# First attention of a four-layer network: a new order of the key blocks, a third ring bank, and values projected by group

### What does this kernel compute?

```python
q = (x @ Wq.T + bq).reshape(b, l, h, hd).transpose(0, 2, 1, 3)
k = (x @ Wk.T + bk).reshape(b, l, h, hd).transpose(0, 2, 1, 3)
v = (x @ Wv.T + bv).reshape(b, l, h, hd).transpose(0, 2, 1, 3)
scores = jnp.einsum('bhqd,bhkd->bhqk', q, k) / math.sqrt(hd)
scores = jnp.where(causal, scores, -jnp.inf)
att = jax.nn.softmax(scores, axis=-1)
out = jnp.einsum('bhqk,bhkd->bhqd', att, v)
return out.transpose(0, 2, 1, 3).reshape(b, l, d) @ Wo.T + bo
```

### What was edited?

The key blocks of a head are taken in the order 0, 7, 1, 6, 2, 5, 3, 4, for the scores, the exponentials, the value products and the row maxima alike. The high part is made by ACT at even positions (blocks 0 to 3) and by DVE at odd ones (4 to 7), the low part by DVE at positions 1 and 3 (blocks 7 and 6) and by POOL otherwise, so each engine has the same blocks as before. Wide scores use two banks of `W`, narrow ones a third, and the fourth becomes the third ring bank. There are four slots for `p`, each as wide as its own two blocks need, so an exponential waits for the low part four steps earlier. Values are projected transposed, a group of eight heads at a time, two steps of projection and eight transposes for a group; three of the four groups are done between the heads. DVE's copies of the probabilities to the high part become a maximum of the operand with itself. The output bias is added to `x` by POOL instead of DVE, and the turn of the second half of the input stands between the first projections.

```diff
-ACT_HI, POOL_LO = 4, 6
+KEYS = (0, 7, 1, 6, 2, 5, 3, 4)
+P_BLOCKS = (8, 3, 7, 4)
+DVE_LO = (1, 3)
...
-    for t in range(3):
-        yield "v", t
+    for half in range(2):
+        yield "proj", 0, 2, half
     for n in range(-2, H1 + 1):
-        for j in range(TT):
-            yield from ring_at(n, j)
-
-
-def ring_at(n, j):
+        for p in range(TT):
+            yield from ring_at(n, p)
+
+
+def ring_at(n, p):
 
     if n + 2 < H1:
-        for b in range(j // HT + 1):
-            yield "row", n + 2, j, b
-    if n == -2 and j < TT - 3:
-        yield "v", j + 3
-    if j == 2 and 0 <= n + 1 < H1:
+        for b in range(KEYS[p] // HT + 1):
+            yield "row", n + 2, KEYS[p], b
+    if p == 2 and 0 <= n + 1 < H1:
         yield "x", n + 1
-    if n >= 0 and n % 8 == 4 and n // 8 < 3 and j in PROJ_AT:
-        which, half = divmod(PROJ_AT.index(j), 2)
-        yield "proj", n // 8 + 1, which, half
-    if j == 6 and set_before(n) is not None:
+    g, at = (n + 4) // 8, (n + 4) % 8
+    if (n, p) in ((-2, 1), (-2, 2)):
+        yield "vt", 0, p - 1
+    if 1 <= g < KT and at == 0 and p in PROJ_AT:
+        which, half = divmod(PROJ_AT.index(p), 2)
+        yield "proj", g, which, half
+    if 1 <= g < KT and at == 1 and p in (3, 5):
+        yield "proj", g, 2, p // 4
+    if 1 <= g < KT and at == 2 and p in (3, 5):
+        yield "vt", g, p // 4
+    if p == 6 and set_before(n) is not None:
...
-            m.p = [a(f"p{i}", [P, T]) for i in range(3)]
+            m.p = [a(f"p{i}", [P, n * P]) for i, n in enumerate(P_BLOCKS)]
+            m.p_hi = [a(f"p_hi{i}", [P, n * P], F32R) for i, n in enumerate(P_BLOCKS)]
+            low = a.at
...
-        return Y[:, 2 + RING[key] % 2, :]
+        return (Y[:, 2, :], Y[:, 3, :], W[:, 3, :])[RING[key] % 3]
...
-        if j < ACT_HI:
-            eng.wait_ge(sem("a1_hi_act"), h * ACT_HI + j + 1)
+        h, p = divmod(s, TT)
+        eng.wait_ge(sem(f"a1_hi_{('act', 'dve')[p % 2]}"), h * HT + p // 2 + 1)
+
+    def wait_lo(eng, s):
+
+        h, p = divmod(s, TT)
+        before = sum(q in DVE_LO for q in range(p))
+        if p in DVE_LO:
+            eng.wait_ge(sem("a1_lo_dve"), h * len(DVE_LO) + before + 1)
         else:
-            eng.wait_ge(sem("a1_hi_dve"), h * (TT - ACT_HI) + j - ACT_HI + 1)
-
-    def wait_lo(eng, s):
-
-        h, j = divmod(s, TT)
-        if j < POOL_LO:
-            eng.wait_ge(sem("a1_lo_pool"), h * POOL_LO + j + 1)
-        else:
-            eng.wait_ge(sem("a1_lo_dve"), h * (TT - POOL_LO) + j - POOL_LO + 1)
-
-    def att1_cols(j):
-        return slice(0, T - j * P)
+            eng.wait_ge(sem("a1_lo_pool"), h * (TT - len(DVE_LO)) + p - before + 1)
+
+    def att1_cols(s):
+        return slice(0, T - KEYS[s % TT] * P)
+
+    def att1_scores(s):
+
+        j = KEYS[s % TT]
+        if j < HT:
+            return W[:, 0:2, :].rearrange("p b c -> p (b c)")[:, j * P:T]
+        return W[:, 2, (j - HT) * P:HALF]
...
+                b = m.bias_o[:, :].rearrange("p (one d) -> p one d", one=1).broadcast_to((P, TT, D))
+                pool.wait_ge(sem("turn_in"), (c.ts[1] + 1) * HT)
+                pool.wait_ge(sem("aux"), c.aux)
+                nc.gpsimd.tensor_tensor(x[:, :, :], x[:, :, :], b, ALU.add).then_inc(sem("a1_x_biased"), 1)
+                pool.wait_ge(sem("a1_x_biased"), 1)
...
                 def exponent(s):
-                    j = s % TT
-                    if s >= 3:
-
-                        wait_lo(act, s - 3)
+                    if s >= 4:
+
+                        wait_lo(act, s - 4)
                     act.wait_ge(sem("a1_st"), s + 1)
-                    src = W[:, 2 * (s % 2):2 * (s % 2) + 2, :].rearrange("p b c -> p (b c)")[:, j * P:T]
-                    nc.scalar.activation(m.p[s % 3][:, att1_cols(j)], src, ACT.Exp, scale=HD1 ** -0.5).then_inc(sem("a1_exp"), 1)
+                    nc.scalar.activation(m.p[s % 4][:, att1_cols(s)], att1_scores(s), ACT.Exp, scale=HD1 ** -0.5).then_inc(sem("a1_exp"), 1)
 
                 def hi(s):
-                    j = s % TT
                     if s >= 4:
 
                         act.wait_ge(sem("a1_pv"), s - 3)
                     act.wait_ge(sem("a1_exp"), s + 1)
-                    w = att1_cols(j)
-                    nc.scalar.activation(m.p_hi[j % 4][:, w], m.p[s % 3][:, w], ACT.Copy).then_inc(sem("a1_hi_act"), 1)
+                    w = att1_cols(s)
+                    nc.scalar.activation(m.p_hi[s % 4][:, w], m.p[s % 4][:, w], ACT.Copy).then_inc(sem("a1_hi_act"), 1)
...
-                def values(t):
-                    key = ("v", t)
+                def values(g, half):
+                    key = ("vt", g, half)
                     ring_full(dve, key)
-                    nc.vector.tensor_tensor(m.vo[:, t, :], ring_bank(key), m.bias_v, ALU.add).then_inc(ring_freed(key), 1)
+                    nc.vector.tensor_copy(m.vo[:, half * HT:(half + 1) * HT, g * P:(g + 1) * P],
+                                          ring_bank(key).rearrange("p (t c) -> p t c", c=P)).then_inc(ring_freed(key), 1)
...
-                    nc.vector.tensor_copy(m.p_hi[j % 4][:, w], m.p[s % 3][:, w]).then_inc(sem("a1_hi_dve"), 1)
+                    w = att1_cols(s)
+                    p = m.p[s % 4][:, w]
+                    nc.vector.tensor_tensor(m.p_hi[s % 4][:, w], p, p, ALU.max).then_inc(sem("a1_hi_dve"), 1)
 
...
-                    if RING[key] >= 2:
-                        pe.wait_ge(ring_freed(key), RING[key] // 2)
-                    return ring_bank(key), sem(f"a1_ring_full{RING[key] % 2}")
+                    if RING[key] >= 3:
+                        pe.wait_ge(ring_freed(key), RING[key] // 3)
+                    return ring_bank(key), sem(f"a1_ring_full{RING[key] % 3}")
...
-                def values(t):
-                    if t == 0:
-                        for unit in range(2, 2 + KT):
-                            weights_ready(unit)
-                    bank, full = ring(("v", t))
-                    for k in range(KT):
-                        ins = mm3(bank, *xt(t // HT, k, *blk(t % HT)), *weights(2 + k), k == 0, k == KT - 1)
+                def turn_values(g, half):
+                    ring_done(pe, ("proj", g, 2, half))
+                    bank, full = ring(("vt", g, half))
+                    for t in range(HT):
+                        ins = nc.tensor.transpose(bank[:, t * P:(t + 1) * P], m.vt[:, half * HALF + t * P:half * HALF + (t + 1) * P], ident[:, :])
                     ins.then_inc(full, 1)
...
-                    first, key = 2 * (s % 2), m.k[h // 2 % 3][:, j * P:(j + 1) * P]
+                    key = m.k[h // 2 % 3][:, j * P:(j + 1) * P]
                     for half in (1, 0) if j < HT else (1,):
                         lo, hi = max(j * P, half * HALF), (half + 1) * HALF
-                        nc.tensor.matmul(W[:, first + half, lo - half * HALF:HALF], key, m.q[h % 4][:, lo:hi], start=True, stop=half != j // HT)
+                        bank = W[:, half if j < HT else 2, :]
+                        nc.tensor.matmul(bank[:, lo - half * HALF:HALF], key, m.q[h % 4][:, lo:hi], start=True, stop=half != j // HT)
...
+                for which in range(2):
+                    project(0, which, 0)
+                turn(c.ts[1])
+                turned_out(c.ts[1])
+                for which in range(2):
+                    project(0, which, 1)
                 for half in range(2):
-                    for which in range(2):
-                        project(0, which, half)
-                for t in range(3):
-                    values(t)
+                    project(0, 2, half)
                 release(("proj", 0, 1, 1), "a")
```

More of the change, by code:

```diff
@@ L352, in build @@
             at = a.at
-            m.p = [a(f"p{i}", [P, T]) for i in range(3)]
+            m.p = [a(f"p{i}", [P, n * P]) for i, n in enumerate(P_BLOCKS)]
+            m.p_hi = [a(f"p_hi{i}", [P, n * P], F32R) for i, n in enumerate(P_BLOCKS)]
+            low = a.at
+            m.p_lo = [a(f"p_lo{i}", [P, n * P], F32R) for i, n in enumerate(P_BLOCKS)]
             end, a.at = a.at, at
[L355 to L358, removed]
+            m.mask_t, a.at = a("mask_t", [P, P]), low
+            m.bias_o, a.at = a("bias_o", [P, D]), end
             m.mask_t_r = a("mask_t_r", [P, P], F32R)
-            m.bias_qk = a("bias_qk", [P, 8])
+            m.bias_qk = a("bias_qk", [P, 3 * KT])
             m.mx = [a(f"mx{i}", [P, TT + HT]) for i in range(2)]
@@ L821, in att1_call @@
                     for j in range(TT):
-                        if n >= 0 and j < POOL_LO:
+                        if n >= 0 and j not in DVE_LO:
                             lo(TT * n + j)
@@ L1097, in att1_call @@
                 act.wait_ge(sem("aux"), c.aux)
-                nc.scalar.activation(m.mask_t_r[:, :], m.mask_t, ACT.Copy).then_inc(sem("a1_mask_t"), 1)
+                nc.scalar.activation(m.mask_t_r[:, :], m.mask_t[:, :], ACT.Copy).then_inc(sem("a1_mask_t"), 1)
```

(114 more changed lines are left out.)

59 lines of the change are left out of this document (30 added, 29 removed).

### Where does the old version spend its time?

The page is one execution under the profiler, slowest core; times in us unless marked ns, Lnnn a source line. Parts: engine busy times, 40 slices in busy tenths (PEclk is TensorE's granted clock), DMA queues, the critical chain, the costliest instruction groups (busy, mean ns, idle before and its releaser), DMA issues. The chain is left out here.

```text
span 3310.9 us, 41018 instructions
## 1 busy us (share of the span) xinstructions
PE 2846.6 (86%) x13928; PEld 2321.6 (70%) x13928; DVE 1836.1 (55%) x3643; ACT 1304.7 (39%) x2427; POOL 1218.2 (37%) x727
## 2 busy tenths in 40 slices
PE   7999999997788888887667678989999898989877
PEld 6787787786566666665455457877777777777765
DVE  4534434545566666555454456666666665656663
ACT  3333333332256555622332213544444443534441
POOL 4454445443467666731120222323132231323222
PEclk9999999998899998998687789999999999999988
DMA  3222222222111111011110110001010000000001
GB/s 114 86 95 94 88 95 86 87 89 91 37 41 30 21 23 30 21 61 61 48 48 33 67 51 20 20 19 38 0 38 10 29 19 19 19 19 19 20 26 54
DMA packets 36856, 154.36 MB, mean 47 GB/s; under 512 B 7496, under 2 KB 8520, under 8 KB 36752
## 3 DMA queue, kind: packets, MB, share of 16 engines
q1 hardware_dynamic: 36752, 153.01, 14.7%
HBM read 137.82 MB, written 2.10 MB: 42 GB/s over the span
## 5 line engine op out<-in xcount | busy, mean ns | idle before, releaser
L694 POOL TENSOR_TENSOR w_lo<-raw,w_hi 128x1024 fp32r<-128x1024 f32 (+1 forms) x288 | 572.0, 1998 | 661.6 <-ACT w_hi L860 659.4
L810 POOL TENSOR_TENSOR a_p_lo<-a_p,a_p_hi 128x1024 fp32r<-128x1024 f32 (+2 forms) x192 | 325.0, 1717 | 178.8 <-ACT a_p_hi L1128 122.9
L860 ACT ACTIVATE w_hi<-raw 128x1024 fp32r<-128x1024 f32 (+1 forms) x272 | 224.7, 843 | 343.5 <-PE Y L406 127.1
L761 POOL TENSOR_TENSOR a_rot<-a_rot,a_by_sin 128x640 f32<-128x640 f32 x64 | 100.3, 1567 | 681.2 <-DVE a_by_sin L1528 681.2
L404 PE MATMUL W<-xt_hi,w_hi 128*128 128x512 f32 (+1 forms) x672 | 266.9, 397 | 18.4 <-issue 7.5
L405 PE MATMUL W<-xt_hi,w_lo 128*128 128x512 f32 (+1 forms) x672 | 265.2, 395 | 0.0
L406 PE MATMUL W<-xt_lo,w_hi 128*128 128x512 f32 (+1 forms) x672 | 265.2, 395 | 0.0
L1566 DVE TENSOR_TENSOR a_pt_lo<-Y,a_pt_hi 128x512 fp32r<-128x512 f32 (+3 forms) x384 | 210.2, 553 | 74.3 <-ACT a_pt_hi L1046 71.7
L1046 ACT ACTIVATE a_pt_hi<-Y 128x512 fp32r<-128x512 f32 (+3 forms) x384 | 186.9, 491 | 149.7 <-PE Y L2132 147.2
L1119 ACT ACTIVATE a_p<-W 128x1024 f32<-128x1024 f32 (+7 forms) x256 | 165.1, 650 | 194.3 <-POOL a_p_lo L810 111.4
L404 PE MATMUL W<-w_hi,xt_hi 128*128 128x512 f32 x592 | 210.6, 356 | 22.7 <-POOL w_lo L694 10.0
(11 more groups left out here) (298 smaller groups left out, 7554.0 us busy)
## 6 DMA issues: line engine op xcount, KB each, us to landing
raw<-in_weights SPq DMA_DIRECT2D x168, 768.0 KB, 4.2
a_k<-a_stage_hi SPq DMA_DIRECT2D x64, 64.0 KB, 2.3
a_q<-a_stage_hi SPq DMA_DIRECT2D x64, 64.0 KB
x<-in_x SPq DMA_DIRECT2D x2, 1024.0 KB, 7.6
a_k<-a_stage_lo SPq DMA_DIRECT2D x32, 64.0 KB, 2.3
a_q<-a_stage_lo SPq DMA_DIRECT2D x32, 64.0 KB
out<-x SPq DMA_DIRECT2D x1, 2048.0 KB, 7.1
f_bias<-in_ffn_b SPq DMA_DIRECT2D x6, 256.0 KB
```

What stands on the lines that cost most here:

```text
L694: nc.gpsimd.tensor_tensor(w_lo[to][:, lo:hi], raw[:, slot, lo:hi], w_hi[to][:, lo:hi].bitcast(F32), ALU.subtract).then_inc(sem(f"w_lo_{par ...
L810: nc.gpsimd.tensor_tensor(m.p_lo[j % 4][:, w], m.p[s % 3][:, w], m.p_hi[j % 4][:, w].bitcast(F32), ALU.subtract)\
L860: nc.scalar.activation(w_hi[slot][:, lo:hi], raw[:, slot, lo:hi], ACT.Sign if sign else ACT.Copy)\
```

### How long did it take before?

| | before |
|---|---|
| time, median of three | 3311.83 us |
| the profiled execution's own time | 3312.73 us |
| its span | 3310.9 us |
| PE busy, of the span | 86% |
| DVE busy | 55% |
| ACT busy | 39% |
| POOL busy | 37% |
| heads of the changed stage | about 890 to 1410 us |
| first and last exponential of that stage | 889.4 and 1409.1 us |

### What was predicted before the run?

The prediction took the order of work, with POOL's subtractions in a row, to bind the heads, and PE next; 30 us there and 17 us ahead make 47 us, so 3265 us, 3238 to 3298 in 8 of 10 cases.

### Faster or slower?

The edit hardly moved the run time (-0.28%).

The changed kernel takes 3302.02 us (median of 20 runs, 3294.53 to 3316.08) against 3312.85 us before (20 runs); the ratio is 0.9972, with a 95% interval of 0.9962 to 0.9981. It is faster by 11 us, where 47 us were forecast.

What follows compares the result with a forecast made beforehand.

Steps and rivals of the forecast that it cites:

- The heads, forecast 30 us shorter: The 32 heads of the first attention: about 490 us in place of 520, with PE the next engine to bind.
- 460 us of work: PE in the heads: its 433 busy us of before plus the values of three groups.
- 27 for values: PE in the heads: matmuls of three groups' values, at most 30 us, say 27 with overlap and transposes added.
- 6% idle: PE in the heads: some 6% idle for what still waits on maxima, transposes and output, giving about 490 us.
- The maximum in place of the copy: DVE's high parts in the heads: the 512-column copy, 1.13 us on average, becomes a maximum, counted at no more.
- POOL no longer binds: POOL in the heads: narrow blocks after wide ones and one more slot spread its 354 us evenly, ending its bind.
- Ahead of the heads, forecast 17 us: Before the first head: values leave a 60 us stretch; 17 of up to 30 us saved, as DVE's maxima for two heads stay.

### Why was the prediction wrong?

The direction was right and the size was not: 11 us against 47 us, which were 30 us in the heads and 17 us ahead of them. The main cause is that two losses ate most of what the new order gave, and the prediction had neither: operations of DVE that wait for POOL, in the heads, and instructions fetched again, in a stage that the diff doesn't touch.

- **The last attention, counted as unchanged: 17 us lost.** The change moved PE's code, and the loop of an attention stage that the diff doesn't touch came to lie where its instructions were fetched again in every second iteration, with PE idle for 4.2 to 4.6 us at the loop's start. The stage went from 1171.1 to 1188.2 us. Increments of a semaphore that nobody waits for, which only moved the loop's place, brought it back to 1171.1 us and the kernel from 3302.0 to 3291.1 us; such increments in the kernel before, which put its loop where the changed kernel has it, made that one 14 us slower (3328.6 against 3314.8 us).
- **The heads, forecast 30 us shorter: 12 us in the profile, some 2 us in the profile with the loop's code moved back.** The forecast took PE for the next engine to bind: 460 us of work, from the 433 of before and 27 for values, at 6% idle, 490 us together. That step failed in both terms. PE was busy for 413 us, less than before (why was not looked for), and idle for 95 of 508 us; 65 us of that were waits for the maxima of 8 columns, which DVE made late. What held the heads was DVE, not PE. It had 337 busy us of 520 before, and the prediction took that number over. But operations of DVE with two operands in SBUF, and copies, that start while POOL subtracts wait for its end: of the 32 maxima of the narrowest block, 30 started while POOL was at work, and all 30 ended 0.15 us after POOL did. Before, POOL's idle stretch let the narrow ones through (6 of 32 started while POOL was at work), and the even spread of POOL's work, which the forecast counted as a gain, took that stretch away. The eight groups of such operations went from 122 to 256 us, DVE to 451 of 508 us. That this waiting costs time is shown: with the same high parts made by an operation with one operand, the 128-column ones took 0.28 us in place of 1.90, the heads 500 us in place of 518, and the kernel 3269.4 us in place of 3291.1, some 20 us less by the ratios to the kernel before (both with the loop's code moved back).
- **Near 490 us by luck.** With the high parts on ACT the heads took 495 us and the kernel 3257.1 us. That is near the heads' forecast by another sum: PE was busy for 416 us and idle for 78. PE's waits for the 8-column maxima are still 65 us there, and 61 us with the one-operand form. The change made the copy of these maxima a two-operand maximum too (1.21 us on average, 0.43 as a copy before), and no run took that back. Moving the transposes that wait for them two steps later gave 11 us (3278.7 us), and most of the waits came back in other places. So what holds the heads at 495 to 500 us stays open.
- **The maximum in place of the copy, counted at no more than the copy's 1.13 us.** For 512 columns that held (0.68 us), for 128 it didn't (1.90 us). The copy put back alone made the kernel 11 us faster (3279.9 against 3291.1 us, both with the loop's code moved back): the maximum waits for POOL just as the copy does, and takes longer once it runs (for 512 columns 0.68 us at its shortest, the copy 0.41).
- **POOL no longer binds: right.** ACT's 111 us of waits for POOL's low parts fell to 19 us. ACT now waits 33 us for DVE's low parts, where it was 13.
- **Ahead of the heads, forecast 17 us: 27 us.** The values that went into the heads, and the turn of the second half between two projections, gave more than was counted. How much each gave was not separated, and the start of the heads differs by up to 5 us between profiles of the same code.
- **A step that the forecast lacked: the tail.** From the last exponential to the last output addition it is 34.4 us in place of 29.9, and 33 to 36 us in every run of the new order; the cause was not looked for.

The Trainium skill, page "SBUF — State Buffer", section "Who interferes with whom", says that a DVE instruction with two SBUF inputs contends with a GpSimd instruction that reads SBUF, and that tensor_reduce never does. The traces agree: 1903 ns with two operands and 276 ns for the reduction, both of 128 columns. The copy, with one operand, waited as well: 1870 ns.

The Trainium skill, page "Runtime: NRT & Kernel Launch", section "Instruction fetch mechanics", says that PE holds 128 KiB of instructions, refilled in blocks of 16 KiB or 256 instructions, and that a taken branch whose target isn't in the current window of two pages costs a fetch before the engine goes on. The changed kernel agrees in kind: in three of six iterations nine packets of 16 KB come, and PE waits at the loop's start. The kernel before doesn't: one iteration is 1719 instructions in its trace, far more than two blocks, and six returns to the loop's start took one packet together. By the page's block size the loop is an estimated 6.7 blocks, so it covers 7 or 8 of them, depending on where it begins. That it covers 8 where it fetches again, and that this is the reason, was not shown.

### What carries over to other kernels?

Before spreading the work of one engine evenly, ask whose waits its idle stretches were hiding: an operation of DVE with two operands in SBUF, or a copy, that started beside a running GpSimd subtraction lasted until that one ended, and an operation of few columns pays most for its work (1.90 us for 0.28); a reduction over one element does the same copy with one operand and didn't wait. When a stage that nobody edited gets slower, compare the instruction packets and the gaps ended by "issue" at its loop's start: here moving the code of a loop was worth 11 to 14 us.

### What was not expected of the hardware?

- A loop of PE repeats without fetching its code (one instruction packet in 920 us) or fetches nine packets in every second iteration, depending on its place; each such iteration is 4.6 to 6.0 us longer.
- An operation of DVE on 8 columns took 1.21 us on average beside POOL's subtractions, 0.16 us at its shortest.
- The heads of one and the same work took 507.8 us in one profile and 517.9 us in another.
